# Reordering the first steps of a two-layer LoRA kernel, and joining two of its matmuls

## The diff under test

SyncE issues the loads of parts 4 and 5 ahead of the stores of parts 0 and 1 and of the last two loads of x. VectorE makes the first two sums of weight tiles itself, straight from the bank in PSUM; GpSimd does the other 14. ScalarE copies the first of parts 2 and 3 before it splits A1, copies parts 4 and 5 early, and splits x's second half behind that. TensorE transposes parts 4 and 5 before the products of parts 0 and 1, transposes B0's first half before step 2 and its second half behind step 2 (both were behind step 1); the sum of B0's halves moves one step later on VectorE. Four idle transposes instead of 14 stand before step 0. The products of A1 with V put high and low halves of V side by side into one matmul of 512 columns, so that a group is 512 + 256 columns in two matmuls instead of three of 256; the two halves of the bank are then added by VectorE (two instructions per pair of parts) instead of one copy by ScalarE.

```diff
@@ -212,6 +212,10 @@
 
         return sum(e < n for e in PART_ENDS)
 
+    def pair_no(n):
+
+        return sorted(PART_ENDS).index(n)
+
     def sum_parts(s):
 
         pair, h = s // 4, s // 2 % 2
@@ -302,8 +306,8 @@
         a1_lo = over("a1_lo", [P, KT, BATCH, RANK], f32r, "x_in", 40 * K1)
         w0_part = over("w0_part", [P, PIN, 4, 2 * P], fp32, "x_in")
         v_part = over("v_part", [P, PRAW, 2, SW], fp32, "c_out", 32 * K1)
-        vp_hi = over("vp_hi", [P, 2, 2, SW], f32r, "c_out", 48 * K1)
-        vp_lo = over("vp_lo", [P, 2, 2, SW], f32r, "c_out", 56 * K1)
+        vp = over("vp", [P, 2, 2, 2, SW], f32r, "c_out", 48 * K1)
+        vp_hi, vp_lo = vp[:, 0, :, :, :], vp[:, 1, :, :, :]
         g_row = [over("g_row0", [P, T], fp32, "h_split"), over("g_row1", [P, T], fp32, "w_second", 4 * K1),
                  over("g_row2", [P, T], fp32, "w_second"), over("g_row3", [P, T], fp32, "w_second", 2 * K1)]
         ag = over("ag", [P, BATCH, KT, RANK], fp32, "c_out", 32 * K1)
@@ -763,11 +768,11 @@
             for b in range(BATCH // 2, BATCH):
                 load_a1(b)
             for n in PARTS_AT[-1]:
+                load_part(n + PIN)
+            for n in PARTS_AT[-1]:
                 store_part(n)
             for two in range(2, KH // 2):
                 load_x_first(two)
-            for n in PARTS_AT[-1]:
-                load_part(n + PIN)
 
             for g in range(NG):
                 q, j = divmod(g, STEPS)
@@ -897,16 +902,16 @@
                                              bass.IndirectOffsetOnAxis(ap=gather[:, layer:layer + 1], axis=0)
                                              ).then_inc(landed, 16)
 
-            for s in range(STEPS):
+            for s in range(2, STEPS):
                 (n0, n1), mm = sum_parts(s), s % 2
                 pool.wait_ge(part_copied, 2 * n1 + mm + 1)
                 if s >= RAW:
                     pool.wait_ge(w_lo_ready, s - RAW + 1)
                 nc.gpsimd.tensor_tensor(w_raw[:, s % RAW, :], v_part[:, n0 % PRAW, mm, :],
                                         v_part[:, n1 % PRAW, mm, :], ALU.add).then_inc(w_summed, 1)
-                if s == 1:
+                if s == 3:
                     gather_rows(0, b0_rows, lora_b0, b0_loaded)
-                if s == 3:
+                if s == 5:
                     gather_rows(1, b1_rows, lora_b1, b1_loaded)
 
             for th in (1, 0):
@@ -953,13 +958,6 @@
                     act_e.wait_ge(gp_done, n - 1)
                 nc.scalar.activation(flat(vp_hi[:, n % 2, :, :]), flat(v_part[:, n % PRAW, :, :]),
                                      ACT.Copy).then_inc(vp_hi_ready, 1)
-
-            def copy_part_g(n):
-
-                pair = PART_ENDS[n]
-                act_e.wait_ge(gp_done, n + 1)
-                nc.scalar.activation(g_row[pair // 2][:, pair % 2 * 2 * P:(pair % 2 + 1) * 2 * P], part_g[:, 0:2 * P],
-                                     ACT.Copy, scale=2.0).then_inc(gp_copied, 1)
 
             def w_split_hi(s):
                 r = s % RAW
@@ -1068,29 +1066,34 @@
             w_split_hi(1)
             for n in PARTS_AT[-1]:
                 split_part_hi(n)
+            n0, n1 = PARTS_AT[0]
+            for mm in range(2):
+                copy_part(n0, mm)
             act_e.wait_ge(a1_loaded, BATCH * 16)
             nc.scalar.activation(a1_hi[:, :, :, :], a1_raw[:, :, :, :].rearrange("p b k r -> p k b r"),
                                  ACT.Copy).then_inc(a1_hi_ready, 1)
-            for n in PARTS_AT[0]:
+            for mm in range(2):
+                copy_part(n1, mm)
+            for n in PARTS_AT[1]:
                 for mm in range(2):
                     copy_part(n, mm)
-            for k in range(KS, KH):
-                x_split_hi(0, k)
+            for n in PARTS_AT[0]:
+                split_part_hi(n)
 
             for g in range(NG):
                 q, j = divmod(g, STEPS)
                 pl, i = divmod(q, NPROD)
                 if g + 2 < NG:
                     w_split_hi(g + 2)
+                if g == 0:
+                    for k in range(KS, KH):
+                        x_split_hi(0, k)
                 load_second(g + 2 + RAW2)
-                for n in parts_split(g)[:1]:
+                for n in parts_split(g)[:1] if g > 1 else []:
                     split_part_hi(n)
-                for n in PART_ENDS:
-                    if PART_G_AT[n] == g:
-                        copy_part_g(n)
-                for n in parts_split(g)[1:]:
+                for n in parts_split(g)[1:] if g > 1 else []:
                     split_part_hi(n)
-                for n in PARTS_AT.get(g, []) if g > 0 else []:
+                for n in PARTS_AT.get(g, []) if g > 1 else []:
                     for mm in range(2):
                         copy_part(n, mm)
                 if g == 2:
@@ -1129,6 +1132,15 @@
                 nc.vector.tensor_tensor(flat(vp_lo[:, n % 2, :, :]), flat(v_part[:, n % PRAW, :, :]),
                                         f(flat(vp_hi[:, n % 2, :, :])), ALU.subtract).then_inc(vp_lo_ready, 1)
 
+            def add_part_g_halves(n):
+
+                pair = PART_ENDS[n]
+                dve.wait_ge(gp_done, n + 1)
+                row = g_row[pair // 2][:, pair % 2 * 2 * P:(pair % 2 + 1) * 2 * P]
+                nc.vector.tensor_scalar(row, part_g[:, 0:2 * P], 2.0, None, ALU.mult).then_inc(gp_moved, 1)
+                dve.wait_ge(gp_moved, pair_no(n) + 1)
+                nc.vector.scalar_tensor_tensor(row, part_g[:, 2 * P:4 * P], 2.0, row, ALU.mult, ALU.add).then_inc(gp_copied, 1)
+
             def w_split_lo(s):
                 dve.wait_ge(w_hi_ready, s + 1)
                 nc.vector.tensor_tensor(flat(w_lo[:, s % RING, :, :]), w_raw[:, s % RAW, :],
@@ -1324,6 +1336,10 @@
             for n in PARTS_AT[-1]:
                 for mm in range(2):
                     dve.wait_ge(part_filled, 2 * n + mm + 1)
+                    if n == 1:
+                        dve.wait_ge(part_copied, mm + 1)
+                        nc.vector.tensor_tensor(w_raw[:, mm, :], part_bank[mm][:, :], v_part[:, 0, mm, :], ALU.add
+                                                ).then_inc(w_summed, 1)
                     nc.vector.tensor_copy(v_part[:, n, mm, :], part_bank[mm][:, :]).then_inc(part_copied, 1)
             dve.wait_ge(ids_col_loaded, 32)
             nc.vector.tensor_copy(ids_value[:, :], ids_col[:, :]).then_inc(ids_value_made, 1)
@@ -1340,28 +1356,30 @@
             dve.wait_ge(a1_hi_ready, 1)
             nc.vector.tensor_tensor(a1_lo[:, :, :, :], a1_raw[:, :, :, :].rearrange("p b k r -> p k b r"),
                                     f(a1_hi[:, :, :, :]), ALU.subtract).then_inc(a1_lo_ready, 1)
-            for k in range(KS, KH):
-                x_split_lo(0, k)
+            for n in PARTS_AT[0]:
+                split_part_lo(n)
 
             for g in range(NG + 4):
                 q, j = divmod(g, STEPS)
                 pl, i = divmod(q, NPROD)
                 if g + 2 < NG:
                     w_split_lo(g + 2)
+                if g == 0:
+                    for k in range(KS, KH):
+                        x_split_lo(0, k)
                 if (v := a_unit_at(g)) is not None:
                     a_add(v)
                 for qq, m in evictions(g):
                     if qq == M5 and m >= 2:
                         evict(qq, m)
-                for n in parts_split(g):
+                for n in PART_ENDS:
+                    if PART_G_AT[n] == g:
+                        add_part_g_halves(n)
+                for n in parts_split(g) if g > 1 else []:
                     split_part_lo(n)
                 if g - 1 in B_AFTER:
                     for n in range(2 * (g - 1), 2 * g):
                         t_copy(n, flat(b0t_raw[:, 4 * n:4 * n + 4, :]))
-                if g == 2:
-                    dve.wait_ge(t_copied, 4)
-                    nc.vector.tensor_tensor(b_half0[:, :], flat(b0t_raw[:, 0:KH, :]), flat(b0t_raw[:, KH:KT, :]),
-                                            ALU.add).then_inc(a_pre_summed, 1)
                 if g == 3:
                     dve.wait_ge(b0t_hi_ready, 2)
                     dve.wait_ge(bias_loaded, 32)
@@ -1370,6 +1388,8 @@
                                             ALU.subtract).then_inc(b0t_lo_ready, 1)
                     nc.vector.tensor_tensor(b0t_lo[:, :, 0:P], b0t_raw[:, :, :], f(b0t_hi[:, :, 0:P]),
                                             ALU.subtract).then_inc(b0t_lo_ready, 1)
+                    nc.vector.tensor_tensor(b_half0[:, :], flat(b0t_raw[:, 0:KH, :]), flat(b0t_raw[:, KH:KT, :]),
+                                            ALU.add).then_inc(a_pre_summed, 1)
                 if g == 4:
                     a_split_lo(0)
                     dve.wait_ge(b1_hi_ready, 1)
@@ -1503,11 +1523,11 @@
                 first = n == min(m for m, p in enumerate(PARTS) if p[0] == pair)
                 for ml in range(KS):
                     mt = mg * KS + ml
```

(21 more changed lines are left out.)

## The computation

```python
# layer 0, B = 8 entries, adapter chosen by index
result = einsum('bsd,od->bso', x, W0) + b0
h      = einsum('bsd,brd->bsr', x, A0[ids0])
x      = x + result + einsum('bsr,bor->bso', h, B0[ids0])
# layer 1
base   = einsum('bti,oi->bto', x, W1) + b1
h      = einsum('bti,bir->btr', x, A1[ids1])
out    = x + base + einsum('btr,bro->bto', h, B1[ids1]) * 2.0
```

## The kernel as it stood

| what | value |
|---|---|
| median of 3 runs | 2075.25 us (2073.71 to 2079.19) |
| the profiled execution | 2073.8 us, span 2071.8 us |
| TensorE matmul busy | 2058.7 us, 99% of the span |
| VectorE busy | 1594.0 us, 77% |
| ScalarE busy | 725.0 us, 35% |
| GpSimd busy | 727.5 us, 35% |
| chain that ended last, by engine | TensorE 89%, VectorE 3%, DMA 1%, issue 1% |
| granted TensorE clock, mean | 0.999 |

### Its profile

How to read it: one execution, slowest core, us unless ns; L and a number is a source line. 1 busy time by engine, 2 the same in 40 slices (tenths; PEclk the granted TensorE clock), 3 DMA queues, 4 the chain that set the end, 5 groups by cost and what they waited for, 6 DMA issues and landing times.

```text
span 2071.8 us, 27937 instructions
## 1 busy us (share of the span) xinstructions
PE 2058.7 (99%) x9416; PEld 1711.9 (83%) x9416; DVE 1594.0 (77%) x2183; ACT 725.0 (35%) x1291; POOL 727.5 (35%) x519
## 2 busy tenths in 40 slices
PE   8999999999999999999999999999999999999999
PEld 7888888888888888888888888888888888888887
DVE  6688967877888787778778667877687876777886
ACT  6562323333233333333333333333333333333332
POOL 3145315451405542213544122544040545131453
PEclk9999999999999999999999999999999999999999
DMA  9887658985747895746896656797564789574776
GB/s 352 268 287 222 203 159 265 290 281 165 236 116 231 251 311 170 214 121 219 235 323 193 201 153 180 214 302 265 156 202 135 219 270 315 146 218 121 219 219 193
DMA packets 284666, 458.04 MB, mean 221 GB/s; under 512 B 27244, under 2 KB 90732, under 8 KB 284012
## 3 DMA queue, kind: packets, MB, share of 16 engines
q1 hardware_dynamic: 216808, 331.97, 51.7%
q10 hardware_dynamic: 67428, 122.19, 19.3%
q0 software_dynamic: 288, 2.10, 0.2%
HBM read 382.75 MB, written 74.45 MB: 221 GB/s over the span
## 4 chain that ended last, share of the span: by engine, by line
PE 89%; DVE 3%; DMA 1%; issue 1%; POOL 0%; ACT 0%; DVEq 0%; ACTq 0%; POOLq 0%
PE acc L1651 28%; PE acc L1662 28%; PE acc L1657 28%; PE h_acc L1555 2%; PE h_acc L1551 2%; PE acc L1565 1%; DMA w_second<-v_t 1%; PE h_acc L1554 1%; DVE w_lo L1134 1%; DMA w_raw<-v_t 0%; DVE c_acc L1242 0%; DVE x_sum L1149 0%; DVE vp_lo L1129 0%; DVE xop_lo L1160 0%; POOL w_raw L935 0%
## 5 line engine op out<-in xcount | busy, mean ns | idle before, releaser
L935 POOL TENSOR_TENSOR w_raw<-w_raw,w_second 128x512 f32<-128x512 f32 x464 | 660.2, 1424 | 1211.7 <-DMA w_second<-wc_t 702.5
L1134 DVE TENSOR_TENSOR w_lo<-w_raw,w_hi 128x512 fp32r<-128x512 f32 x672 | 584.8, 873 | 413.4 <-ACT w_hi L972 411.1
L972 ACT ACTIVATE w_hi<-w_raw 128x512 fp32r<-128x512 f32 x672 | 424.2, 632 | 1225.1 <-PE acc L1662 1059.9
L1651 PE MATMUL acc<-xop_hi,w_hi 128*128 128x512 f32 x2688 | 724.4, 390 | 1.9 <-DVE c_out L1291 1.2
L1657 PE MATMUL acc<-xop_lo,w_hi 128*128 128x512 f32 x2688 | 722.6, 390 | 0.0
L1662 PE MATMUL acc<-xop_hi,w_lo 128*128 128x512 f32 x2688 | 722.2, 390 | 0.3 <-DVE w_lo L1134 0.2
L1662 PEld LDWEIGHTS acc<-xop_hi,w_lo 128*128 128x128 f32 x2688 | 503.4, 188 | 105.0 <-DVE w_lo L1134 1.0
L1651 PEld LDWEIGHTS acc<-xop_hi,w_hi 128*128 128x128 f32 x2688 | 502.3, 188 | 105.5 <-ACT w_hi L972 2.9
L1657 PEld LDWEIGHTS acc<-xop_lo,w_hi 128*128 128x128 f32 x2688 | 503.5, 188 | 103.8 <-DVE xop_lo L1160 0.3
L1160 DVE TENSOR_TENSOR xop_lo<-x_sum,xop_hi 128x512 fp32r<-128x512 f32 x240 | 158.5, 680 | 3.8 <-ACT xop_hi L988 3.0
L1149 DVE TENSOR_TENSOR x_sum<-x_in 128x512 f32<-128x512 f32 x160 | 155.3, 970 | 0.7
(11 more groups left out here) (117 smaller groups left out, 1026.5 us busy)
## 6 DMA issues: line engine op xcount, KB each, us to landing
w_raw<-wc_t SPq DMA_DIRECT2D x448, 256.0 KB, 3.7
w_second<-wc_t ACTq DMA_DIRECT2D x320, 256.0 KB, 4.3
w_raw<-v_t SPq DMA_DIRECT2D x208, 256.0 KB, 4.2
w_second<-v_t ACTq DMA_DIRECT2D x144, 256.0 KB, 4.8
x_in<-x_t SPq DMA_DIRECT2D x128, 256.0 KB, 5.8
out_t<-c_out SPq DMA_DIRECT2D x128, 256.0 KB, 5.1
w_part<-w_t SPq DMA_DIRECT2D x32, 512.0 KB, 7.6
v_t<-v_part SPq DMA_DIRECT2D x32, 512.0 KB, 7.8
```

The source lines that it names most:

```text
L935: nc.gpsimd.tensor_tensor(w_raw[:, r, :], w_raw[:, r, :], w_second[:, n % RAW2, :], ALU.add if sign > 0 else ALU.subtract).then_inc(w_summ ...
L972: nc.scalar.activation(flat(w_hi[:, s % RING, :, :]), w_raw[:, r, :], ACT.Copy).then_inc(w_hi_ready, 1)
L1134: nc.vector.tensor_tensor(flat(w_lo[:, s % RING, :, :]), w_raw[:, s % RAW, :], f(flat(w_hi[:, s % RING, :, :])), ALU.subtract).then_inc(w_ ...
L1651: nc.tensor.matmul(bank[:, :], w_hi[:, s % RING, kk, :], xop_hi[:, place, :], start=(k == 0), stop=False)
```

## Expected

TensorE, busy through 99% of the span, was taken as the bound, so its early stalls were priced: -2.9 - 1.2 + 0.1 + 1.0 = -3.0 us, giving 2072.2 us, 8 in 10 between 2067.5 and 2076.5.

## Measured

Run time stayed within half a per cent, up by 0.29%.

The kernel after takes 2081.66 us (median of 9 runs, 2081.06 to 2084.37), the kernel before beside it 2076.03 us. The ratio is 1.0029, interval 1.002 to 1.0038: 0.29% slower, where 2072.2 us was forecast, and outside the range of 2067.5 to 2076.5 us. The profiled execution of after has a span of 2079.2 us, that of before 2071.8 us; before's (2073.8 us) is one of its fastest, so single traces set side by side show somewhat more than the ratio does.

What follows compares the result with a forecast made beforehand.

Steps and rivals of the forecast that it cites:

- Eight small sums moved to VectorE, which has slack: Beyond the first dozens of us: the change reaches nothing except these sums, which VectorE's slack absorbs; no cost counted.
- Products of 768 columns either way, so nothing: A1's products with V: they keep 768 columns per group, so nothing is counted.
- 2.9 us from parts 4 and 5, loaded earlier: Behind step 1: the 2.1 us load wait and some 1 us of lower clock both go, about -2.9 us.
- 1.2 us in step 1, from the copy of part 2 going first: Step 1: TensorE's 1.17 us wait for ScalarE's copy, which stood behind A1's split, goes: -1.2 us.
- Four idle transposes against VectorE's two sums, nothing in sum: Before step 0: ten fewer transposes give -1.25 us, VectorE's sums ahead of x's low halves cost +1.4 us; they cancel.
- About 1 us more for B0's second half behind step 2: Before step 3's extra products: TensorE's 0.8 us wait for B0's low half grows, estimated +1 us.
- The way to the other side that was named: Steps 0 and 1: TensorE idles some 2 us, the clock falls; with a longer B0 wait, about 2079 us.

Runs made afterwards that it cites:

- the same kernel without the hold: The kernel after with VectorE's two instructions for the last four parts moved ahead of the diagonal sum of x: 2077.63 us, ratio 1.001.

## Afterwards

### Why the prediction was wrong

The main cause of the slowdown is one small sum put late on a busy queue. The change lets VectorE add the two halves of A1's product with V (two instructions of 0.42 us, eight times) where ScalarE used to copy them (0.38 us). The last time, these instructions stand on VectorE behind a sum that waits 5.38 us for a load of x, and behind a low half; TensorE needs the bank that they empty, and waits 4.55 us for it at step 19. Behind the wait part of that step runs at the lower clock (granted clock 0.50, 1.2 GHz, from 172 to 175 us; the step takes 4.48 us instead of 3.02). With these two instructions moved ahead of that sum, and nothing else, TensorE took 9.19 us over steps 18 and 19 instead of 15.46, and the ratio to the kernel before fell from 1.0029 to 1.001.

The place alone did not set the size. The load was there 1.7 us before TensorE needed the bank, but the two instructions' predecessors took 3.64 and 1.75 us beside sums by GpSimd, where the same operations took 4 x 0.28 and 0.68 us elsewhere in the run. An estimate from these rows gives some 2.6 of the 4.55 us to that; it was not tested at this place.

- **"Eight small sums moved to VectorE, which has slack", so nothing beyond the first dozens of us matters.** This is the step that failed. VectorE's 77% is a mean over the whole span; the price of a moved instruction is where it stands in a queue that is worked in program order, how slow the instructions in front of it are, and who waits for its result. ScalarE, the engine it was taken from, had been idle 4.90 us at that place. With the wider products and VectorE's sums alone, in the old order, the kernel took 2081.31 us against 2075.26 (ratio of the runs 1.0021, interval 1.0011 to 1.0032); with the new order alone, and the old products, 2075.91 us (0.9998).
- **Products of 768 columns either way, so nothing.** On TensorE nearly right, with a small gain: from step 5 to step 11, where no new wait falls, the start against before improves by 0.44 us in after (+1.67 to +1.23) and not at all with the old products put back (+1.16 throughout). The cost lay with the sums: beside step 19, step 12 slips by 1.83 us in after, where TensorE waits for low halves that VectorE makes late; with the products and their sums alone it slips by 1.82 us, with the order alone not at all.
- **2.9 us from parts 4 and 5, loaded earlier.** The wait of 2.1 us for their load did go, but TensorE's work moved up against the next two waits. The products of parts 2 and 3 now follow those of parts 0 and 1 directly and wait 2.78 us for part 2's low half, which takes 2.95 us instead of 1.2 beside a sum of GpSimd's. With that sum held back it takes 1.23 us. The Trainium skill, "SBUF — State Buffer", section "Who interferes with whom", says that a VectorE instruction with two SBUF inputs contends with a GpSimd instruction that reads SBUF; the trace agrees, with 2.95 us against 1.23. Yet step 2 started only 0.20 us earlier without it (0.52 us against the same kernel without the hold), since the gather of B0's rows, issued later than before by the change, then held TensorE for 1.78 us. The granted clock fell in after too (0.85 and 0.81 in the two windows from 25 to 35 us), so this part of the gain did not come either. Step 2 starts 0.79 us earlier than in before, not 4, and that much is owed to B0's second half: its eight transposes, 1.03 us, now come behind step 2.
- **1.2 us in step 1, from the copy of part 2 going first.** Right: the wait of 1.17 us went, and step 1 ended 1.90 us earlier than before. A wait of 1.33 us for another copy by ScalarE came behind it, ahead of part 5.
- **Four idle transposes against VectorE's two sums, nothing in sum.** The sums took 0.69 and 0.68 us, as priced, but the low halves of x started at 10.13 us instead of 10.21: the first copy of a part began at 5.46 instead of 6.01 us (between runs it varied from 5.34 to 6.01), and a cast ahead of the low halves took 0.15 instead of 0.86 us. The low halves themselves took 2.49 us instead of 2.94: every kernel run here in which GpSimd still made the first two sums shows 2.94, every other one 2.49. Step 0 started 1.03 us and ended 0.54 us earlier.
- **About 1 us more for B0's second half behind step 2.** The wait itself did not grow (0.8 us in both); but step 3, which starts level with before, takes 5.44 us instead of 4.34, with a wait of 0.91 us for a copy by ScalarE, which stood behind B0's split. The size (1.10 us) came out right by luck, at another place: a copy by ScalarE, not B0's low half.
- **The way to the other side that was named**, idle TensorE and a lower clock before step 0, did not come: the granted clock was 1.00 up to 25 us.

What stays open: with the last sum early the ratio is 1.001 with an interval that touches 1.0, so what is left of the loss can't be told from none. GpSimd's share in the wait at step 19 is an estimate; holding its sums back there was not tried. That the 1.8 us at step 12 come from VectorE's longer queue is read from the traces and was not undone by itself.

### What to carry to other kernels

Before an instruction is moved to another engine, look up what that engine does and waits for just ahead of the place where it will stand, how slow that work is there, and which engine needs the result; the engine's mean busy share says none of this. A result that frees a bank for the bottleneck engine should stand ahead of anything that waits for a load or runs slowly beside another engine. And a wait taken away is worth only the distance to the next one: here a wait of 2.1 us for a load, one of 2.8 us for a low half and one for a gather lay within some 6 us of each other.

### What was not expected of the hardware

- One stall of 4.55 us in an otherwise busy TensorE was followed by a granted clock of 0.50 (1.2 GHz) from 172 to 175 us: four matmuls of 512 columns took 2.04 us against 1.18 us. This added about a third to the price of the wait.
- A VectorE low half beside GpSimd's sums took 2.95 us instead of 1.2 us, and 1.23 us once the sum was held back. The record counts the whole 2.95 us as busy, so VectorE's busy share contains time that the other engine cost it.
- A stall is partly given back: without the stall at step 19 the kernel stood 5.90 us ahead at step 20, but only 3.26 us at step 38, where TensorE met evictions of VectorE's (1.7 us of waits) that the stall had hidden.
